# Experts: SiLU kept in PSUM and weighted from there, gate and up announced apart, four product buffers, three buffers for reloaded weights

### Which function is being tuned?

```python
def _moe(x, wr, wg, wu, wd):                    # E, K, H, FF = 8, 2, 128, 256
    probs = jax.nn.softmax(x @ wr, axis=-1)
    topv, topi = jax.lax.top_k(probs, K)
    topv = topv / jnp.sum(topv, axis=-1, keepdims=True)
    comb = jnp.sum(jax.nn.one_hot(topi, E, dtype=x.dtype) * topv[..., None], axis=-2)
    out = jnp.zeros_like(x)
    for e in range(E):
        h = jax.nn.silu(x @ wg[e]) * (x @ wu[e])
        out = out + comb[..., e:e + 1] * (h @ wd[e])
    return out
...
for l in range(L):                              # L = 4
    x = clip(x + _attention(_rms(x, ln1_w[l]), ...), -100, 100)
    x = clip(x + _moe(_rms(x, ln2_w[l]), wr[l], wg[l], wu[l], wd[l]), -100, 100)
```

### What was edited?

SiLU is written back into the PSUM bank it was read from. The multiplication by the routing weight comes first and reads SiLU from PSUM and the spread weights from SBUF; the multiplication by up comes second and reads the SBUF product and the other PSUM bank. Gate and up, one stage of six matmuls before, are two stages of three with a semaphore each: SiLU waits for gate alone, and each waits for its own bank to come free. The product buffer `gate` has four places in place of three. The reloaded weight halves have three places in place of two, the third of them in memory shared with the staging buffers, and a reload waits for the expert three back in place of two back, and for the store of its own expert in place of all eight. The copy of the experts' sum (`Yc`) waits for one more norm. Several estimated durations in the scheduler are other numbers, so the fixed order of instructions differs on every engine in the four layers.

```diff
+GATES = 4
...
-        stage("vector", ("Nv", q), 1560, ("scalar", ("Ns", q, 1)))
+        stage("vector", ("Nv", q), 2400, ("scalar", ("Ns", q, 1)))
...
-        stage("vector", ("Nm", q), 1700, ("scalar", ("Nd", q)))
+        stage("vector", ("Nm", q), 2500, ("scalar", ("Nd", q)))
...
-            stage("scalar", ("Nh", q, h), 650, ("tensor", ("T", q, h)), *old)
-            stage("vector", ("Nl", q, h), 700, ("scalar", ("Nh", q, h)))
+            stage("scalar", ("Nh", q, h), 690, ("tensor", ("T", q, h)), *old)
+            stage("vector", ("Nl", q, h), 740, ("scalar", ("Nh", q, h)))
...
-            stage("scalar", ("Yc", g, c), 630, ("tensor", ("Y", (g * E + E - 1) * 4 + 2 * c + 1)), ("tensor", ("T", 4 * l + 2 + b, 1)))
+            stage("scalar", ("Yc", g, c), 630, ("tensor", ("Y", (g * E + E - 1) * 4 + 2 * c + 1)), ("tensor", ("T", min(4 * l + 3 + b, NORMS - 1), 1)),
+                  ("tensor", ("Yt", g - 1, c)) if g else None)
...
-        stage("vector", ("Nc", 4 * (l + 1) + b), 650, ("vector", ("Yx", g, 1)))
+        stage("vector", ("Nc", 4 * (l + 1) + b), 1400, ("vector", ("Yx", g, 1)))
...
-            stage("vector", ("K", l, n, c), 900, ("scalar", ("H", l, n, c, u)))
+            stage("vector", ("K", l, n, c), 1440, ("scalar", ("H", l, n, c, u)))
...
-        l, b = w // (B * E), w // E % B
+        l, b, e = w // (B * E), w // E % B, w % E
...
-        used = ("tensor", ("Y", 4 * w - 5)) if w > 1 else None
...
-            stage("sync", ("Er", w), 1300, ("land", ("Es", l * B * E + E - 1)), ("land", ("Es", l * B * E + E - 2)), used)
-            stage("land", ("Er", w), 2500, ("sync", ("Er", w)))
+            used = ("tensor", ("Y", 4 * (w - 3) + 3)) if e > 2 else ("tensor", ("Y", 4 * (w - 3) + 3)) if e else ("gpsimd", ("El", w - 1))
+            stage("sync", ("Er", w), 1050, ("land", ("Es", w - E)), ("land", ("Es", w - 3)) if e in (1, 2) else None, used)
+            stage("land", ("Er", w), 4500, ("sync", ("Er", w)))
...
-        past = (w - 2 if w % E > 1 else w - 2 - E) if w > 1 else None
-        stage("sync", ("Ew", w), 2000, ("gpsimd", ("El", past)) if w > 1 else None, attended)
+        past = (w - 2 if e > 1 else w - 2 - E) if w > 1 else None
+        staged = ("tensor", ("Y", 4 * (w - 2) + 3)) if e == 0 and l else ("gpsimd", ("El", past)) if w > 1 else None
+        used = ("tensor", ("Y", 4 * (w - 2 + (e == 0)) + 3)) if w > 1 else None
+        stage("sync", ("Ew", w), 1500, staged, attended)
...
-        stage("gpsimd", ("El", w), 1950, ("scalar", ("Eh", w)))
-        stage("sync", ("Es", w), 1300, ("gpsimd", ("El", w)))
-        stage("land", ("Es", w), 2500, ("sync", ("Es", w)))
+        stage("gpsimd", ("El", w), 2070, ("scalar", ("Eh", w)))
+        stage("sync", ("Es", w), 900, ("gpsimd", ("El", w)))
+        stage("land", ("Es", w), 4500, ("sync", ("Es", w)))
...
-        start = [("scalar", ("S", l, HEADS - 1, TPB - 1, TPB - 1)), ("scalar", ("J", l, HEADS - 1, 1))] if n % UNITS < 2 else \
-            [("scalar", ("Si", n - 2)), ("vector", ("Hf", n - 2))]
+        vacant = ("scalar", ("J", l, HEADS - 1, 1) if n % UNITS else ("S", l, HEADS - 1, TPB - 1, TPB - 1))
+        start = [vacant, vacant] if n % UNITS < 2 else [("vector", ("Hw", n - 2)), ("vector", ("Hf", n - 2))]
...
-            stage("sync", ("B", k), 650, ("land", ("Gd", g)), ("vector", ("Hw", 2 * k - 5)) if k > 2 else None)
-            stage("land", ("B", k), 2500, ("sync", ("B", k)))
-        stage("tensor", ("U", n), 1300, ("land", ("Er", w)) if b else ("gpsimd", ("El", w)), ("vector", ("Nl", 4 * l + 2 + b, c)), *start)
-        stage("scalar", ("Si", n), 610, ("tensor", ("U", n)), ("gpsimd", ("Hl", n - 3)) if n > 2 else None)
-        stage("vector", ("Hf", n), 700, ("scalar", ("Si", n)))
-        stage("vector", ("Hw", n), 700, ("vector", ("Hf", n)), ("land", ("B", k)))
-        stage("scalar", ("Hh", n), 630, ("vector", ("Hw", n)), ("tensor", ("Y", n - 3)) if n > 2 else None)
+            stage("sync", ("B", k), 400, ("land", ("Gd", g)), ("vector", ("Hw", 2 * k - 5)) if k > 2 else None)
+            stage("land", ("B", k), 2900, ("sync", ("B", k)))
+        split = ("land", ("Er", w)) if b else ("gpsimd", ("El", w))
+        stage("tensor", ("Ug", n), 680, split, ("vector", ("Nl", 4 * l + 2 + b, c)), *start[:1], ("tensor", ("Uu", n - 1)) if n else None)
+        stage("tensor", ("Uu", n), 680, ("tensor", ("Ug", n)), *start[1:])
+        stage("scalar", ("Si", n), 610, ("tensor", ("Ug", n)))
+        stage("vector", ("Hw", n), 690, ("scalar", ("Si", n)), ("land", ("B", k)), ("gpsimd", ("Hl", n - GATES)) if n >= GATES else None)
+        stage("vector", ("Hf", n), 690, ("vector", ("Hw", n)), ("tensor", ("Uu", n)))
+        stage("scalar", ("Hh", n), 630, ("vector", ("Hf", n)), ("tensor", ("Y", n - 3)) if n > 2 else None)
...
-            stage("vector", ("Nc", q), 650, ("vector", ("O", l, LAST[b], TPB - 1)))
+            stage("vector", ("Nc", q), 1200, ("vector", ("O", l, LAST[b], TPB - 1)))
...
+        qs2_1, hidh, hidl, est1, eh2 = over("qs2_1", [P, NCH, GQ, CH], F32R, [("hidh", [P, 3, 512], F32R)], [("hidl", [P, 3, 512], F32R)], [("est1", [P, WE], F32), ("eh2", [P, WE], F32R)])
...
+        est0, el2 = over("est0", [P, WE], F32, [("el2", [P, WE], F32R)])
+        est = [est0, est1]
+        qs1_1, eh1, el1, gate = over("qs1_1", [P, NCH, GQ, CH], F32R, [("eh1", [P, WE], F32R)], [("el1", [P, WE], F32R)], [("gate", [P, GATES, 512], F32)])
+        eh = [sb("eh0", [P, WE], F32R, where=second), eh1, eh2]
+        el = [sb("el0", [P, WE], F32R, where=second), el1, el2]
...
+        def held(w):
...
+            return (w % E + 2) % 3 if w // E % B else w % 2
...
+        def reloads(w):
...
+            return sum(held(v) == held(w) and v // E % B for v in range(w + 1))
...
-                    if w > 1:
+                    if e == 0 and l:
+                        sp.wait_ge(s_yd, 4 * (w - 1))
+                    elif w > 1:
...
-                    sp.wait_ge(s_yd, 4 * (w - 1))
-                    for k in range(2):
-                        sp.wait_ge(s_es[k], 32 * (E // 2) * (w // (B * E) + 1))
-                    sp.dma_start(eh[w % 2][:, :].bitcast(F32), halves[w % E, 0]).then_inc(s_er[w % 2], 16)
-                    sp.dma_start(el[w % 2][:, :].bitcast(F32), halves[w % E, 1]).then_inc(s_er[w % 2], 16)
+                    l, e = w // (B * E), w % E
+                    if e:
+                        sp.wait_ge(s_yd, 4 * (w - 2))
+                        sp.wait_ge(s_es[(w - 3) % 2], 32 * ((split(w - 3) + 1) // 2 if e < 3 else (split(w) + 1) // 2))
+                    else:
+                        sp.wait_ge(s_el, split(w - 1))
+                    sp.wait_ge(s_es[w % 2], 32 * ((split(w) + 1) // 2))
+                    sp.dma_start(eh[held(w)][:, :].bitcast(F32), halves[e, 0]).then_inc(s_er[held(w)], 16)
+                    sp.dma_start(el[held(w)][:, :].bitcast(F32), halves[e, 1]).then_inc(s_er[held(w)], 16)
...
-                        a.wait_ge(s_yd, 4 * (w - 1))
+                        a.wait_ge(s_yd, 4 * (w - 1 + (w % E == 0)))
...
-                    a.wait_ge(s_gu, n + 1)
-                    if n > 2:
-                        a.wait_ge(s_hl, n - 2)
-                    act(gate[:, n % 3, :], banks[2 * n % 4], ACT.Silu).then_inc(s_si, 1)
+                    a.wait_ge(s_gg, n + 1)
+                    act(banks[2 * n % 4], banks[2 * n % 4], ACT.Silu).then_inc(s_si, 1)
...
-                    a.wait_ge(s_hw, n + 1)
+                    a.wait_ge(s_hf, n + 1)
...
-                    act(hidh[:, n % 3, :], gate[:, n % 3, :], ACT.Copy).then_inc(s_hh, 1)
+                    act(hidh[:, n % 3, :], gate[:, n % GATES, :], ACT.Copy).then_inc(s_hh, 1)
...
-                    a.wait_ge(s_nt, 2 * (4 * (g // B) + 2 + g % B) + 2)
+                    a.wait_ge(s_nt, 2 * min(4 * (g // B) + 3 + g % B, NORMS - 1) + 2)
+                    if g:
+                        a.wait_ge(s_yt, 2 * (g - 1) + c + 1)
...
-                mm(dst, eh[w % 2][:, w0:w0 + P], xh[:, cs], start=True, stop=False)
-                mm(dst, eh[w % 2][:, w0:w0 + P], xl[:, cs], start=False, stop=False)
-                return mm(dst, el[w % 2][:, w0:w0 + P], xh[:, cs], start=False, stop=True)
...
-            def up2(n):
+                mm(dst, eh[held(w)][:, w0:w0 + P], xh[:, cs], start=True, stop=False)
+                mm(dst, eh[held(w)][:, w0:w0 + P], xl[:, cs], start=False, stop=False)
+                return mm(dst, el[held(w)][:, w0:w0 + P], xh[:, cs], start=False, stop=True)
...
+            def gate2(n):
...
-                cs = slice(b * SEQ + c * CH, b * SEQ + (c + 1) * CH)
...
-                    t_.wait_ge(s_er[n // 4 % 2], 32 * ((split(n // 4) + 1) // 2))
+                    t_.wait_ge(s_er[held(n // 4)], 32 * reloads(n // 4))
...
-                if n % UNITS < 2:
-                    t_.wait_ge(s_ex, (l + 1) * N_ATTN + 4)
+                if n % UNITS > 1:
+                    t_.wait_ge(s_hw, n - 1)
```

(79 more changed lines are left out.)

### What does the profiler show before the change?

The page is one execution under the profiler, slowest core; times in us unless marked ns, Lnnn a source line. Parts: engine busy times, 40 slices in busy tenths (PEclk is TensorE's granted clock), DMA queues, the critical chain, the costliest instruction groups (busy, mean ns, idle before and its releaser), DMA issues. The chain is left out here.

```text
span 3696.5 us, 54839 instructions
## 1 busy us (share of the span) xinstructions
PE 3358.9 (91%) x17992; PEld 2197.7 (59%) x17992; DVE 2844.3 (77%) x4443; ACT 1704.4 (46%) x3165; POOL 2066.7 (56%) x1583
## 2 busy tenths in 40 slices
PE   5799999957999998899999988999998889999996
PEld 2455555445666666666666666666666666666664
DVE  7877866466778867888888778788887788888686
ACT  3276666532444446443434554443445544343463
POOL 2100000014778776667877656777867658787774
PEclk8588978977999999999999999999999999999999
DMA  0000000023222215522222244232214433222143
GB/s 16 1 2 2 2 1 1 18 60 92 61 67 66 63 36 163 147 61 67 65 64 60 91 130 128 68 71 64 64 35 129 149 88 69 62 68 69 33 150 106
DMA packets 139611, 248.16 MB, mean 67 GB/s; under 512 B 28416, under 2 KB 55936, under 8 KB 139072
## 3 DMA queue, kind: packets, MB, share of 16 engines
q1 hardware_dynamic: 139328, 244.64, 25.4%
HBM read 82.17 MB, written 27.53 MB: 30 GB/s over the span
## 5 line engine op out<-in xcount | busy, mean ns | idle before, releaser
L1090 ACT ACTIVATE prob<-psA 128x512 f32<-128x512 f32 x1152 | 644.4, 596 | 1083.6 <-PE psO L1416 502.1
L940 POOL TENSOR_TENSOR xw<-xw,prob 128x512 f32<-128x512 f32 x672 | 873.1, 1299 | 251.5 <-ACT prob L1090 183.1
L1683 DVE TENSOR_REDUCE mxp<-psA 128x1 f32<-128x512 f32 (+3 forms) x864 | 535.6, 664 | 50.5 <-PE psA L1381 25.9
L1657 DVE RECIPROCAL rden<-psO 128x256 f32<-128x256 f32 x256 | 448.9, 1753 | 140.0 <-PE psO L1429 125.2
L1401 PE MATMUL psA<-qs,ks 128*128 128x512 f32 x1152 | 529.0, 459 | 10.9 <-ACT prob L1090 7.2
L963 POOL TENSOR_TENSOR hidl<-gate,hidh 128x512 fp32r<-128x512 f32 x256 | 380.8, 1501 | 226.9 <-ACT hidh L1142 226.0
L1378 PE MATMUL psA<-ks,qs 128*128 128x512 f32 (+2 forms) x1472 | 477.0, 400 | 19.5 <-DVE ks L1795 7.4
L940 POOL TENSOR_TENSOR xw<-prob 128x512 f32<-128x512 f32 x224 | 292.9, 1308 | 294.6 <-ACT prob L1090 144.3
L1402 PE MATMUL psA<-qs,ks 128*128 128x512 f32 x1152 | 454.8, 395 | 0.0
L1604 DVE TENSOR_REDUCE mxp<-psA 128x1 f32<-128x512 f32 x512 | 315.5, 683 | 44.7 <-PE psA L1216 44.7
L1020 ACT ACTIVATE pr<-psA 128x512 f32<-128x512 f32 x512 | 271.5, 599 | 134.3 <-PE psA L1227 132.9
(11 more groups left out here) (255 smaller groups left out, 6416.4 us busy)
## 6 DMA issues: line engine op xcount, KB each, us to landing
qs<-normed SPq DMA_DIRECT2D x256, 256.0 KB, 4.3
rbp<-rab SPq DMA_DIRECT2D x256, 192.0 KB, 3.5
spread<-routing_weights SPq DMA_DIRECT2D x128, 256.0 KB, 3.3
qs<-qs SPq DMA_DIRECT2D x64, 256.0 KB, 3.1
expert_weight_halves<-eh SPq DMA_DIRECT2D x32, 384.0 KB, 2.9
expert_weight_halves<-el SPq DMA_DIRECT2D x32, 384.0 KB, 3.6
eh<-expert_weight_halves SPq DMA_DIRECT2D x32, 384.0 KB, 3.4
el<-expert_weight_halves SPq DMA_DIRECT2D x32, 384.0 KB, 4.6
```

The source lines that it names most:

```text
L940: g.tensor_tensor(psum_k[:, t % 2, :], before, prob[:, i % 4, :], ALU.add).then_inc(s_su, 1 if kt > 1 else 2 + (t == 1))
L1090: act(prob[:, k % 4, :], psS[:, k % 2, :], ACT.Exp, scale=float(HD) ** -0.5).then_inc(s_ex, 1)
L1657: vec.reciprocal(rden[:, :], psO[t % 2][:, 256:512]).then_inc(s_rd, 1)
L1683: vec.tensor_reduce(dst, bank, AX.X, ALU.max).then_inc(s_mr, 1)
```

### How fast was the old version?

| | |
|---|---|
| median of 3 runs | 3678.31 us (3677.76 to 3689.44) |
| profiled execution | 3698.25 us, span 3696.5 us |
| PE busy | 3358.9 us (91%), 17992 matmuls |
| DVE busy | 2844.3 us (77%) |
| ACT busy | 1704.4 us (46%) |
| POOL busy | 2066.7 us (56%) |
| mean granted TensorE clock | 0.941 |

### Did it help?

Change in run time: -2.8%.

The changed kernel takes 3584.8 us (median of four runs, 3576.16 to 3599.24) beside 3683.88 us for the kernel before (median of four, 3677.76 to 3704.82; with one run more than above): ratio 0.9717, 95% interval 0.9683 to 0.9751, so 2.8% faster. That is 104 us by the ratio, and 99 us between the two medians. The forecast was 3640 us with 3605 as its lower end.

What follows compares the result with a forecast made beforehand. The prediction took TensorE to bound the kernel where the change acts. Gains of 29 + 5 + 10 = 44 us, less 6 us given back, took 3678 us to 3640 us, with a range of 3605 to 3675 us.

Steps and rivals of the forecast that it cites:

- What bounds the stretch: In the expert stretches TensorE bounds the kernel; only its idle time counts, some 11 to 14 us in each of two.
- The third place: Before the gate and up matmuls, reload starts a whole expert earlier: about 29 us of the 32.4 us wait saved.
- The chain down: Before the matmuls down, earlier SiLU and cheaper weighting save 10 of 20.5 us that TensorE waited for the low half.
- The wait for split weights: Before gate and up matmuls, 15.3 us of other idle time, mostly this wait in the first sequence: 5 us saved.
- Gate and up apart: In the chain to the low half, SiLU starts three matmuls earlier, about 1.2 us, counted within the 10 us.
- The new order: Across the kernel, the new order of instructions makes waits fall elsewhere: 6 us of the gain given back.
- The rival forecast: Reordered attention meets new PSUM bank waits, about 15 us a layer, giving about 3695 us; slower by over 0.3%: 0.09.

### Why was the prediction wrong?

The direction was right and the size was not: a gain of 38 us was forecast, and 104 us (2.8%) were measured by the ratio, 99 us by the medians. The main cause is SiLU kept in PSUM and weighted first from there, which shortens the chain between the matmuls up and the matmuls down. With that part alone the kernel before went from 3685.95 to 3627.67 us. The third place for reloaded weights alone took it to 3641.8 us, and giving gate and up one wait again in the changed kernel cost 0.46%. The shares 1.62%, 1.21% and 0.46% sum to 2.83%, the measured gain, but by chance: taken back from the finished kernel the operand's place cost 0.8% and the third place 0.41%, so the parts partly stand in for each other. The 0.46% and the 0.41% are not clear of the noise, as the intervals of those two kernels (0.9729 to 0.9798 and 0.9728 to 0.9789) overlap that of the changed one (0.9683 to 0.9751).

**What bounds the stretch.** The forecast said that TensorE bounds the kernel there and that only its idle time, some 11 to 14 us in each of two stretches, can be won. This step set the gain too low from the start. The eight expert stretches lost 120.9 us, but TensorE's idle time in them fell only from 766.0 - 675.1 = 90.9 us to 645.1 - 612.1 = 33.0 us. The other 63 us were booked as busy. The timeline of the kernel before shows how (start us, us):

```profile
1487.65 0.80 PE L1441 MATMUL psA<-xh,eh 128*128 128x512 f32 x1 [2.62 <-DMA el<-expert_weight_halves]
...
1489.52 0.63 PE L1442 MATMUL psA<-xl,eh 128*128 128x512 f32 x1
1489.95 0.63 PE L1443 MATMUL psA<-xh,el 128*128 128x512 f32 x1
...
1492.05 0.40 PE L1442 MATMUL psA<-xl,eh 128*128 128x512 f32 x1
1492.29 0.40 PE L1443 MATMUL psA<-xh,el 128*128 128x512 f32 x1
1492.53 0.40 PE L1441 MATMUL psA<-xh,eh 128*128 128x512 f32 x1
```

A matmul of 512 columns is shown as 0.40 us long, but the next one starts 0.24 us later, so where the next one comes later than that, up to 0.16 us of gap hides in "busy". At 1489.5 the same matmuls start 0.43 us apart: TensorE was at 1.2 GHz there, after it had stood idle for 2.62 us until a reload landed, and back at 2.4 GHz in the lower three lines. The idle time is named, the slow 3.4 us behind it are not (granted clock 0.5 from 1487.6 to 1491.0 us). In the eight stretches the granted clock was 0.5 for 64.6 us before and 13.7 us after.

An estimate from the starts of the 512-column matmuls divides the 63 us: gaps hidden at 2.4 GHz fell from 38 to 17 us; the slow pace itself cost 21 us before (112 matmuls that started at a granted clock of 0.5) and 4.5 us after (26 of them), and gaps hidden between these another 5 us before; the remaining 20 us are mostly work that moved out of the stretches (40 fewer 512-column matmuls, and smaller ones; a second sequence's stretch holds 385 matmuls and not 407). No run isolates these shares.

The Trainium skill, in Perfetto Trace Analysis, Identifying the Most-Contended Engine, says that matmul busy time is no good measure of how close a kernel is to its limit, because matmuls are pipelined, and takes the busy share of weight loads instead, beside the share of peak arithmetic. The trace agrees: in the expert stretches the weight loads were busy for 505 of 766 us (66%) before, where the matmul row said 88%, and for 485 of 645 us (75%) after.

**The third place: 29 us forecast.** It gave 45 us alone and about 15 us as the last part. The mechanism was right: the 32.4 us wait for the reload is gone. The slow clock is not gone with it: with the third place alone the granted clock was still 0.5 for 57.7 us of the expert stretches (64.6 us before), and with SiLU in PSUM alone for 10.2 us. And the forecast read that wait as the reload's own. It was in large part a late end of the chain: the reload may start only when the expert two back has done its last matmul down. With SiLU in PSUM alone, and the reload untouched, TensorE waited 8.4 us for it. With new scheduler numbers alone the wait fell from 32.4 to 12.5 us and the kernel did not get faster at all.

**The chain down: 10 us forecast.** This term failed most: it was priced at 10 us and was worth about 60. It was read from the 20.5 us in which TensorE waited for the low half by name, and the 86 us taken from VectorE were put down as off the path. The shorter durations were foreseen: the weighting went from 1018 to 688 ns (682 forecast) and GpSimd's subtraction from 1501 to 1303 ns (less was forecast, without a number). Their worth was not: with SiLU in PSUM and weighted first from there, and nothing else, the kernel before got 58 us faster by the medians and 60 us by the ratio, and its expert stretches shrank from 766.0 to 671.9 us. From a unit's first matmul to its finished low half the mean was 8.1 us before and 6.5 us in that kernel. The chain has more users than the matmuls down: the banks that the next unit needs, the product buffer and the reload wait for it too, each under another name in the profile. The wait for the reload, for one, fell to 8.4 us. The length of the chain does not rank the kernels by itself, though: its mean was 7.4 us in the changed kernel and 8.8 us with the third place alone, which was faster than before all the same.

That VectorE and GpSimd slow each other is seen directly. The kernel before, from its timeline (start us, us):

```profile
1394.45 1.82 POOL L959 TENSOR_TENSOR el<-est,eh 128x768 fp32r<-128x768 f32 x1
...
1395.15 1.67 DVE L1821 TENSOR_TENSOR gate<-gate,spread 128x512 f32<-128x512 f32 x1
...
1397.45 0.69 DVE L1821 TENSOR_TENSOR gate<-gate,spread 128x512 f32<-128x512 f32 x1
1397.57 1.73 POOL L963 TENSOR_TENSOR hidl<-gate,hidh 128x512 fp32r<-128x512 f32 x1 [1.30 <-ACT hidh L1142]
```

The first weighting starts while GpSimd works from SBUF, lasts 1.67 us, and ends 0.55 us after GpSimd's instruction at 1396.27. The second starts with GpSimd idle and lasts 0.69 us; GpSimd's subtraction, which starts 0.12 us into it, is the one that is longer, 1.73 us and not the usual 1.3. Over the kernel before, the 35 weightings that met no GpSimd instruction took 691 ns on average and the 73 that lay wholly inside GpSimd's work 1211 ns; in the changed kernel these are 684 and 690 ns. The Trainium skill says in SBUF — State Buffer, Who interferes with whom, that a VectorE instruction with two SBUF inputs contends with a GpSimd instruction that reads SBUF, because its second input comes through a read interface that the two engines share, and that one with at most one SBUF input doesn't (outside VectorE's two-port modes). The trace agrees with both halves, in the mean and in the single case above.

How much of the 60 us is this collision: with the same order of instructions and SiLU in SBUF the kernel took 3660.36 us, with SiLU in PSUM 3627.67 us, so 33 us (30 us by the ratios). From the first softmax exponential of the four layers on, in one execution of each, the difference was 51 us, so the share is between a half and three quarters. In the changed kernel putting SiLU back into SBUF cost 33 us by the medians and 30 us by the ratios (3617.67 and 3584.8 us), but there SiLU also waited 19.2 us for a free place in the product buffer. The rest of the 60 us came with weighting first and the layout that follows. Which of these two does it stays open; a run that keeps the old layout with the swapped multiplications wasn't tried.

**The wait for split weights: 5 us forecast.** TensorE waited 11.4 us for them before and 6.4 us after, so the size was right. That was luck, as no cause was given for it: the wait was still 11.4 us with the third place alone and 6.5 us with SiLU in PSUM alone, so this too came with the shorter chain.

**Gate and up apart.** The forecast had it as 1.2 us earlier for SiLU, within the same 10 us. Three matmuls that start 0.23 us apart are 0.7 us; 1.2 us is three times their recorded length of 0.4 us. SiLU started 1.10 us behind its unit's first matmul in the changed kernel and 1.78 us with one wait for both. Taken back alone it cost about 17 us by the ratios and 11 us from the first softmax exponential on, not clear of the noise.

**The new order: 6 us given back.** New scheduler numbers alone moved the time by 0.12%, with an interval that holds zero. The rival forecast, 15 us a layer of new waits in attention, didn't come: the four attention stretches took 2052.7 us before and 2045.0 us after. With the new numbers alone they took 2060.8 us, with 18.6 us more of TensorE waiting for the softmax result, so a small part of that rival was there and the rest of the change covered it.

### What carries over to other kernels?

Where a chain of small steps on several in-order engines feeds matmuls, don't price a shorter chain by the waits that carry its name: a late chain also shows as a late reload, a late bank and a slow clock, and a wait that shrinks by name can give nothing (here 20 us less of waiting for the reload, and no gain). Look at how far apart matmuls start, or at the busy share of weight loads, before calling TensorE's stretch full. Where VectorE multiplies two SBUF operands beside a working GpSimd, put one operand in PSUM if a bank is free: the duration's spread (682 to 2281 ns here) shows the collision.

### What did the runs show of the hardware?

- A VectorE multiplication of 128x512 float32 with both operands in SBUF took 682 to 2281 ns, 691 ns on average where GpSimd was idle and 1211 ns where GpSimd worked throughout, and 675 to 693 ns in all 256 cases with one operand in PSUM.
- The collision works both ways: before, GpSimd's subtraction had two lengths, near 1.3 us and near 1.74 us (123 of the 256 were over 1.4 us); with SiLU in PSUM alone 9 of 256 were over 1.4 us.
- In the eight expert stretches TensorE's granted clock was 0.5 for 64.6 us before, 57.7 us with the third place alone, 10.2 us with SiLU in PSUM alone and 13.7 us after. Matmuls of 512 columns started 0.43 us apart at that clock and 0.23 us apart at 2.4 GHz.
- ScalarE's SiLU took 583 ns written back to the bank that it read, and 595 ns written to SBUF.
